# Routed feed-forward tiles shared by pairs of token groups, in an adaptive-layernorm block with attention and eight experts

### What does this kernel compute?

```python
mod = (silu(c) @ wmod).reshape(16, 6, 1, 128)
sa, ca, ga, sb, cb, gb = (mod[:, i] for i in range(6))   # ga and gb are kept at 0.25 or more in size
h = layernorm(x) * (1 + ca) + sa
q = relu(h @ W_q.T + b_q); k = relu(h @ W_k.T + b_k); v = h @ W_v.T + b_v
A = sigmoid(h @ W_a.T + b_a)
wk = k * exp(cumsum(log(A + 1e-6), axis=1, reverse=True))
scores = where(tril, einsum('btd,bsd->bts', q, wk), 0)
x = x + ga * (einsum('bts,bsd->btd', scores, v) / (scores.sum(-1, keepdims=True) + 1e-6))
h = layernorm(x) * (1 + cb) + sb
w, idx = top_k(h @ Wg.T + bg, 2); w = softmax(w)
y = einsum('eth,eoh->eto', relu(einsum('td,ehd->eth', h, W1) + b1), W2) + b2   # for all experts
x = x + gb * einsum('eto,te->to', y, (one_hot(idx, 8) * w[..., None]).sum(1))
```

### What does the change do?

Group 0 keeps its own 15 tiles. Groups 1 and 2, 3 and 4, 5 and 6 share a set of 16 + 7 = 23 tiles. The first group of a pair is given slots as before; the second one's rows fill up the last tile of each expert and take further tiles behind all of the first group's. Both are scattered as soon as they are routed; the pair's units run in the two periods that follow the second one's scatter. So there are 84 routed units instead of 105: 8, 7, 12, 11, 12 and 11 in periods 2 to 7 (none in slot 2, none in slot 0 of periods 2 and 3), and 23 behind period 7. The slots of a second group take more steps on VectorE; the two slot buffers in DRAM, cleared at the start, grow from 16 to 24 tiles each; five groups instead of three are finished behind period 7, the last behind the last dense unit.

```diff
-CHUNKS = ((0,), (1,), (2,), (3,), (4,), (5,), (6,))
+CHUNKS = ((0,), (1, 2), (3, 4), (5, 6))
...
+TILE_STEPS = {g: sum(9 if o != CHUNKS[CHUNK_OF[o]][0] else 4 for o in range(g)) for g in CHUNK_OF}
+PASSED = [sum(3 if len(groups) == 2 else 1 for groups in CHUNKS[:c]) for c in range(len(CHUNKS))]
...
-PLAN = ((0, 0, 0, 0), (0, 0, 0, 0), *((4, 4, 4, 3),) * 6)
+PLAN = ((0, 0, 0, 0), (0, 0, 0, 0), (0, 4, 0, 4), (0, 4, 0, 3), (4, 4, 0, 4), (4, 4, 0, 3), (4, 4, 0, 4), (4, 4, 0, 3))
...
-STAGED_EARLY = (1, 2, 3, 4, 5, 6)
-GATHERS = ((), (), (), (0,), (1,), (2,), (3,), (4,), (5, 6))
-FINALS = {(4, 0): 0, (5, 0): 1, (6, 0): 2, (7, 0): 3}
-FINALS_BEHIND = {97: 4, 105: 5, 110: 6}
-BIAS_T, BIAS_MM = 96, 99
+STAGED_EARLY = (1, 2, 3)
+GATHERS = ((), (), (), (), (0,), (), (1,), (2,), (3, 4, 5, 6))
+FINALS = {(5, 0): 0, (7, 0): 1}
+FINALS_BEHIND = {62: 2, 76: 3, 85: 4, 89: 5, 91: 6}
+LEARNT = {1: 0, 3: 1, 5: 2, 7: 3}
+BIAS_T, BIAS_MM = 64, 67
...
@@ GpSimd
-            def scatter(c, first, last):
+            def scatter(g, first, last):
...
+                c = CHUNK_OF[g]
+                pool.wait_ge(h2_done, g + 1)
+                pool.wait_ge(slot_done, g + 1)
+                pool.wait_ge(cleared[c % 2], 16)
...
@@ ScalarE
             ffn(G, 0)
+            store_final(FINALS_BEHIND[len(UNITS) - 1])
...
@@ VectorE
-            def slots_of(c):
...
+            def slots_of(g):
+                c, half = CHUNK_OF[g], g % 2
+                second, n = g != CHUNKS[c][0], J * (CHUNKS[c].index(g) + 1)
+                dve.wait_ge(count_mm, g + 1)
+                total = bank_e[:, E * J:E * J + E]
+                ranks = bank_e[:, 0:E * J].rearrange("p (e j) -> p e j", e=E)
...
+                nc.vector.tensor_reduce(tiles_e[:, second, :], over[:, :, 0:n], AX.X, ALU.add).then_inc(tiles_step, 1)
+                dve.wait_ge(tiles_step, TILE_STEPS[g] + 2)
+                if not second:
...
+                    firsts = starts_e[:, 0, :].unsqueeze(2).to_broadcast([P, E, J])
+                else:
+                    nc.vector.tensor_tensor(added_e[:], tiles_e[:, 1, :], tiles_e[:, 0, :], ALU.subtract).then_inc(tiles_step, 1)
+                    nc.vector.scalar_tensor_tensor(out=past[:], in0=tiles_e[:, 0, :].unsqueeze(2).to_broadcast([P, E, J]),
+                                                   scalar=float(P), in1=ranks, op0=ALU.mult, op1=ALU.is_le).then_inc(tiles_step, 1)
+                    dve.wait_ge(tiles_step, TILE_STEPS[g] + 4)
+                    nc.vector.tensor_tensor_scan(ends_e[:, 1, :], ones_e[:], added_e[:], ends_e[:, 0, E - 1:E],
+                                                 ALU.mult, ALU.add).then_inc(tiles_step, 1)
+                    dve.wait_ge(tiles_step, TILE_STEPS[g] + 5)
+                    nc.vector.tensor_tensor(starts_e[:, 1, :], ends_e[:, 1, :], added_e[:], ALU.subtract).then_inc(tiles_step, 1)
+                    dve.wait_ge(tiles_step, TILE_STEPS[g] + 6)
+                    nc.vector.tensor_tensor(jump_e[:], starts_e[:, 1, :], ends_e[:, 0, :], ALU.subtract).then_inc(tiles_step, 1)
+                    dve.wait_ge(tiles_step, TILE_STEPS[g] + 7)
+                    nc.vector.tensor_tensor(past[:], past[:], jump_e[:].unsqueeze(2).to_broadcast([P, E, J]), ALU.mult).then_inc(tiles_step, 1)
+                    dve.wait_ge(tiles_step, TILE_STEPS[g] + 8)
+                    nc.vector.tensor_tensor(past[:], past[:], starts_e[:, 0, :].unsqueeze(2).to_broadcast([P, E, J]), ALU.add).then_inc(tiles_step, 1)
+                    dve.wait_ge(tiles_step, TILE_STEPS[g] + 9)
+                    firsts = past[:]
+                nc.vector.scalar_tensor_tensor(out=spot[:], in0=firsts, scalar=float(P), in1=ranks, op0=ALU.mult,
+                                               op1=ALU.add).then_inc(spot_done, 1)
...
+            def experts_of(c):
...
+                nc.vector.tensor_reduce(among[:, 0:n], passed[:, 0:n], AX.XY, ALU.add).then_inc(passed_done, 1)
+                dve.wait_ge(passed_done, PASSED[c] + 3)
...
+                    nc.vector.tensor_tensor(tile_expert[:, c, 0:n], among[:, 0:n], behind[:, 0:n], ALU.add).then_inc(experts_known, 1)
...
-                elif p == CHUNKS[CHUNK_OF[p]][-1]:
-                    slots_of(CHUNK_OF[p])
                 else:
-                    count_of(p)
+                    slots_of(p)
+                    if p == CHUNKS[CHUNK_OF[p]][-1]:
+                        experts_of(CHUNK_OF[p])
...
@@ TensorE
+                    pe.wait_ge(slot_done, g)
...
-                if p:
-                    learn_experts(p - 1, slice(0, 2 * Q))
+                if p in LEARNT:
+                    learn_experts(LEARNT[p], slice(0, 2 * Q))
```

More of the change, by code:

```diff
@@ L216, in adaln_block @@
         share = sb("share", [P, G, K, J])
-        count = sb("count", [P, 2, E, J])
         over = sb("over", [P, E, MAX_GROUPS * J])
-        tiles_e = sb("tiles_e", [P, E])
-        ends_e = sb("ends_e", [P, E])
-        starts_e = sb("starts_e", [P, E])
+        tiles_e = sb("tiles_e", [P, 2, E])
+        ends_e = sb("ends_e", [P, 2, E])
+        starts_e = sb("starts_e", [P, 2, E])
+        added_e = sb("added_e", [P, E])
+        jump_e = sb("jump_e", [P, E])
+        past = sb("past", [P, E, J])
         spot = sb("spot", [P, E, J])
@@ L224, in adaln_block @@
         slot = sb("slot", [P, G, J, K], U32)
-        passed = sb("passed", [1, MAX_TILES, E - 1])
+        passed = sb("passed", [1, MAX_TILES, 2, E - 1])
+        behind = sb("behind", [1, MAX_TILES])
+        among = sb("among", [1, MAX_TILES])
         tile_expert = sb("tile_expert", [1, len(CHUNKS), MAX_TILES], I32)
@@ L272, in adaln_block @@
             "logits_mm logits_done top_done gap_done shares_done place_done chosen_done onehot_done")
-        member_done, so_far_done, count_mm, count_done, tiles_step, spot_done, spot_k_done, slot_done, passed_done = sems(
-            "member_done so_far_done count_mm count_done tiles_step spot_done spot_k_done slot_done passed_done")
+        member_done, so_far_done, count_mm, tiles_step, spot_done, spot_k_done, slot_done, passed_done = sems(
+            "member_done so_far_done count_mm tiles_step spot_done spot_k_done slot_done passed_done")
         experts_known = sem("experts_known")
@@ L426, in rstd_of_x2 @@
                 nc.gpsimd.tensor_tensor(rstd[:], var_eps[:], half_power[:], ALU.pow).then_inc(rstd2, 1)
-            def scatter(c, first, last):
[L430 to L439, removed]
+            def scatter(g, first, last):
[3 more added lines that the diff above has]
+                pool.wait_ge(cleared[c % 2], 16)
+                if c >= 2:
+                    for q, quad in enumerate(QUADS):
+                        if quad.chunk == c - 2:
+                            pool.wait_ge(x_loaded[q % RING], 16 * (q // RING + 1))
+                for j, k in [(j, k) for j in range(J) for k in range(K)][first:last]:
                     nc.gpsimd.indirect_dma_start(
@@ L458, in _ @@
             for p in range(G):
-                ended = [c for c, groups in enumerate(CHUNKS) if groups[-1] == p - 1]
-                for c in ended:
-                    scatter(c, 0, J)
+                if p:
+                    scatter(p - 1, 0, J)
                 rstd_of_x2(p)
-                for c in ended:
-                    scatter(c, J, J + K)
+                if p:
+                    scatter(p - 1, J, J + K)
                 if p + 2 < G:
                     rstd_of_in(p + 2)
-                for c in ended:
-                    scatter(c, J + K, None)
+                if p:
+                    scatter(p - 1, J + K, K * J)
                 for g in GATHERS[p]:
@@ L728, in route @@
                                              ALU.mult, ALU.add).then_inc(so_far_done, 1)
-            def slots_of(c):
-                groups, n = CHUNKS[c], J * len(CHUNKS[c])
-                dve.wait_ge(count_mm, groups[-1] + 1)
+            def slots_of(g):
+                c, half = CHUNK_OF[g], g % 2
+                second, n = g != CHUNKS[c][0], J * (CHUNKS[c].index(g) + 1)
+                dve.wait_ge(count_mm, g + 1)
                 total = bank_e[:, E * J:E * J + E]
+                ranks = bank_e[:, 0:E * J].rearrange("p (e j) -> p e j", e=E)
@@ L735, in slots_of @@
                 nc.vector.tensor_tensor(over[:, :, 0:n], total.unsqueeze(2).to_broadcast([P, E, n]),
                                         full_tiles[:, 0:n].unsqueeze(1).to_broadcast([P, E, n]), ALU.is_gt).then_inc(tiles_step, 1)
[L737 to L755, removed]
@@ L756, in slots_of @@
-                nc.vector.tensor_tensor(passed[:, 0:TILES[c], :], tile_no[:, 0:TILES[c]].unsqueeze(2).to_broadcast([1, TILES[c], E - 1]),
-                                        ends_e[0:1, 0:E - 1].unsqueeze(1).to_broadcast([1, TILES[c], E - 1]),
-                                        ALU.is_ge).then_inc(passed_done, 1)
-                dve.wait_ge(passed_done, c + 1)
```

(50 more changed lines are left out.)

### What did one profiled run look like?

How to read it: one execution, slowest core, us unless ns; L and a number is a source line. 1 busy time by engine, 2 the same in 40 slices (tenths; PEclk the granted TensorE clock), 3 DMA queues, 4 the chain that set the end, 5 groups by cost and what they waited for, 6 DMA issues and landing times.

```text
span 280.0 us, 5428 instructions
## 1 busy us (share of the span) xinstructions
PE 240.3 (86%) x1689; PEld 204.3 (73%) x1689; DVE 156.2 (56%) x657; ACT 147.0 (53%) x397; POOL 132.4 (47%) x150
## 2 busy tenths in 40 slices
PE   5878797869989998997899789997797789999982
PEld 5455686758887887786878687887686689867762
DVE  2685878784439534965486737643660303453364
ACT  2213442445765575566556664774377347563530
POOL 6100218554404576557645773775477407217200
PEclk9599999999999999999999999999999959999999
DMA  6599914198298429944994399459746953323011
GB/s 180 192 280 349 352 34 153 40 307 282 73 332 261 152 79 284 348 149 119 325 307 148 85 314 335 162 166 325 255 154 208 327 190 84 105 75 81 24 39 37
DMA packets 61067, 53.99 MB, mean 193 GB/s; under 512 B 5080, under 2 KB 56944, under 8 KB 61040
## 3 DMA queue, kind: packets, MB, share of 16 engines
q1 hardware_dynamic: 52640, 43.72, 48.0%
q0 software_dynamic: 3584, 7.35, 9.0%
q10 hardware_dynamic: 4816, 2.58, 3.5%
HBM read 18.12 MB, written 14.76 MB: 117 GB/s over the span
## 4 chain that ended last, share of the span: by engine, by line
PE 57%; DVE 17%; ACT 12%; issue 5%; DMA 3%; POOL 3%; SPq 1%; ACTq 0%; DVEq 0%; POOLq 0%
PE y L954 20%; PE hidden L954 17%; PE bank_b L954 6%; PE bank_e L954 4%; ACT relu L554 3%; ACT h2T L489 3%; ACT xn L511 3%; PE bank_a L954 2%; PE bank_c L1079 2%; DVE yq L795 2%; PE bank_d L1019 2%; POOL h_slots L440 1%; DMA xg<-h_slots 1%; PE bank_d L954 1%; DVE part L813 1%
## 5 line engine op out<-in xcount | busy, mean ns | idle before, releaser
L954 PE MATMUL y<-wall,relu 128*128 (+1 forms) x508 | 79.6, 286 | 12.6 <-ACT relu L554 11.2
L954 PEld LDWEIGHTS y<-wall,relu 128*128 128x128 f32 x508 | 66.3, 192 | 24.9 <-ACT relu L554 16.1
L554 ACT ACTIVATE relu<-hidden,wst 128x128 f32<-128x128 f32 x210 | 65.3, 369 | 36.0 <-PE hidden L954 35.8
L440 POOL DMA_INDIRECT h_slots<-h,slot x56 | 58.5, 1045 | 53.1 <-issue 53.1
L452 POOL DMA_INDIRECT yg<-y_slots,slot x56 | 53.5, 955 | 36.9 <-issue 16.5
L954 PE MATMUL hidden<-xgT,wst 128*128 128x128 f32 x420 | 64.5, 279 | 0.9 <-issue 0.9
L954 PEld LDWEIGHTS hidden<-xgT,wst 128*128 128x128 f32 x420 | 56.0, 195 | 1.6 <-issue 1.5
L795 DVE TENSOR_TENSOR yq<-y,wst 128x512 f32<-128x512 f32 (+1 forms) x26 | 16.9, 651 | 61.6 <-PE y L954 61.6
L426 POOL TENSOR_TENSOR rstd<-var_eps,half_power 128x4 f32<-128x4 f32 x8 | 8.3, 1040 | 23.1 <-DVE var_eps L627 23.1
L511 ACT ACTIVATE xn<-x_all,shift,rstd 128x128 f32<-128x128 f32 x32 | 13.1, 483 | 8.6 <-DVE shift L695 6.1
L561 ACT ACTIVATE relu<-hidden,column_data 128x512 f32<-128x512 f32 x16 | 10.9, 686 | 12.4 <-PE hidden L954 12.4
(11 more groups left out here) (145 smaller groups left out, 371.0 us busy)
## 6 DMA issues: line engine op xcount, KB each, us to landing
wst<-wall SPq DMA_DIRECT2D x105, 193.0 KB
xg<-h_slots SPq DMA_DIRECT2D x21, 256.0 KB, 3.5
y_slots<-yq SPq DMA_DIRECT2D x21, 256.0 KB
x_all<-x_dram SPq DMA_DIRECT2D x8, 256.0 KB, 6.9
h_slots<-zeros SPq DMA_DIRECT2D x2, 1024.0 KB, 9.2
rows<-gate_rows SPq DMA_DIRECT2D x8, 256.0 KB, 7.3
out_dram<-x_all ACTq DMA_DIRECT2D x7, 256.0 KB, 2.3
xg<-h_slots SPq DMA_DIRECT2D x7, 192.0 KB, 4.1
```

The source lines that it names most:

```text
L440: nc.gpsimd.indirect_dma_start(h_slots[c % 2], bass.IndirectOffsetOnAxis(ap=slot[:, g, j, k:k + 1], axis=0), h2[:, g % 4, j, :], None).the ...
L554: last = nc.scalar.activation(relu[:, u % 2, hb, 0:P], ps[:, hb * P:(hb + 1) * P], ACT.Relu, bias=staged[:, hb:hb + 1])
L954: return nc.tensor.matmul(dst, lhsT, rhs, start=start, stop=stop)
```

### What were the times without the change?

| | before |
|---|---|
| time, median of 3 | 284.9 us (284.51 to 285.05) |
| profiled execution: its own time | 281.77 us |
| profiled execution: span | 280.0 us |
| busy: TensorE / VectorE / ScalarE / GpSimd | 86% / 56% / 53% / 47% of the span |
| granted TensorE clock, mean | 0.976 of full speed |
| chain that ended last: PE / DVE / ACT / issue | 57% / 17% / 12% / 5% |
| units: routed, dense | 105, 8 |

### What was expected?

TensorE was taken to bound the periods, down to a floor of 18.4 us. About -30.5 us saved and +16 given back made -14.5 to -16 us: 269.5 us, 8 times in 10 between 263 and 276.

### Faster or slower?

Change in run time: -5.2%.

The changed kernel takes 270.66 us (median of 4 runs, 268.38 to 275.31) against 284.75 us: a ratio of 0.948, 95% interval 0.942 to 0.954, 14.1 us faster. One of the four runs, 275.31 us, ran at a lower granted clock (0.921 against 0.951 to 0.952) and is not in the ratio. The profiled execution took 270.74 us with a span of 268.5 us. TensorE is busy for 227.8 us instead of 240.3; its mean granted clock is 0.952 instead of 0.976.

The account below looks back on a forecast made before the run.

Parts of the forecast that it names:

- TensorE bounds the periods: Where the change acts, TensorE sets the period length; a unit costs 1.01 us, about 1.1 with its transposes.
- Periods 2 and 3: Lose 7 and 8 units, about 7.5 us each, down to 20.5 us, just above the floor.
- The periods save 30.5 us in sum: Periods 1 to 7 together get about 30.5 us shorter, as 29 units leave periods 2 to 7.
- Period 1: Loses some 1.5 us, because it no longer ends on the first load of routed rows.
- Periods 4 to 7: Lose 3 or 4 units each, about 3.5 us each, since empty slot 2 shows the wait for modulated rows.
- 8 units more behind period 7: The stretch behind period 7 takes 8 more units at 1.1 us, giving back 9 us.
- a wait for group 2: Group 2 is finished behind unit 62, right behind its gather; ScalarE stalls there, about +2 us.
- a clock of 0.85 that stays: The stretch behind period 7, 22.1 us before, keeps its granted clock of 0.85.
- Five more slot steps in three periods: Three second groups add five dependent steps of 0.2 us each, +3 us, about half hidden.
- The last additions ahead of the last dense sums: On VectorE the last group's additions now stand ahead of the last dense sums, +2.5 us.
- Larger buffers to clear: At the kernel's start, clearing the larger buffers costs +1 us.
- The other side: Rows scattered and loaded late keep every period's length; about 299 us; held unlikely, slower given 0.03.

### Why was the prediction right, and where its sum was not?

The prediction said 269.5 us, by the TensorE time of 21 units; 270.66 us was measured. The main cause is shown: **the kernel gets faster because about 20 tiles of routed work are gone. For the full gain the gathers, the indirect DMAs by which GpSimd brings a group's results back, also have to move later, and the changed program moves them.** Taking 20 units out of the kernel before, with nothing shared, and each gather one period later gave 268.2 us, a ratio of 0.946 (0.938 to 0.953), as much as the change (0.947 and 0.948). Taking the 20 units out alone gave 0.975; moving the gathers alone gave 1.012. The sharing is what makes the tiles dispensable for any input; a speed of its own is not seen. That gathers left in place would have held back the changed kernel too was not tried; its trace points that way, as the last results of group 0 are stored only at 110.19 us, in period 4, and a gather in period 3 would have had to wait for them.

- **TensorE bounds the periods, at about 1 us for a unit.** Right where nothing else came in. Periods 2 and 3 lost 6.75 and 7.4 us with 7 and 8 units fewer, 0.96 and 0.92 us each. When matmuls of 19.7 us were added to the changed kernel on TensorE alone, its trace grew by 6.5 us from period 1 on, about half of the gain; six waits of 1.11 us took up 6.7 us of the rest. Adding the weight copies of 22 units instead cost 2.2 us in the trace. What the relus and the stores of the units cost besides was not tried.
- **The periods save 30.5 us in sum.** Too much: it was 24.7 us, with 3.55 us of waits for slots in it that the prediction counted apart. Period 1 gave 1.6 us where 1.5 was expected. Periods 4 to 7, reckoned at 3.5 us each, gave 2.0, 3.0, 2.4 and 1.7. Two more terms were not in the sum: a wait of 1.06 us for routed rows in period 4, behind the short period 3 (it was gone when added matmuls made period 3 1.3 us longer), and a granted clock of 0.94, 0.93 and 0.93 in periods 4 to 6 (1.00 before). With idle transposes in TensorE's waits that clock returned to 1.00 and the three periods became 2.4 us shorter.
- **8 units more behind period 7 cost 9 us, and a wait for group 2 adds 2 us, at a clock of 0.85 that stays.** The units and the wait were right, the clock was not: the stretch took 31.3 us against 22.1, 9.2 more. TensorE waited for ScalarE's relus by 0.52, 0.81 and, for group 3, 1.62 us. The low clock had moved ahead of the stretch (0.98 in it now), so that its first three units took 5.1 us instead of 7.3, which hid about 2 us of the 11.
- **Five more slot steps in three periods, 3 us, half of it hidden.** The size was right, the hiding was not: TensorE waited 0.71, 0.70 and 2.14 us for the slots, at the start of periods 3, 5 and 7.
- **The last additions ahead of the last dense sums, 2.5 us.** It was 1.5 us: the stretch from the first dense unit to the end went from 34.8 to 36.35 us, and TensorE waited 1.44 us for VectorE near its end. That the place of the last additions makes this wait is not shown: the kernel with 20 units fewer and later gathers, whose last additions stand two units from the end as before, waited 1.44 us too.
- **Larger buffers to clear, 1 us.** Nothing: in an execution of the changed kernel with the same clock at the start, period 1 began at 40.06 us, against 40.19 before.
- **The other side, 299 us, by rows that are scattered and loaded too late.** It did not come (the 16 us given back would make it 301), but its mechanism was near. With 20 units out and the gathers left where they were, the store of a group's last results fell behind a later group's load in SyncE's queue, a gather waited 5.92 us for it on GpSimd and held up the scatters and the `rstd` behind it, and period 4 grew to 30.2 us, above the 28.8 of before. The prediction looked at TensorE's chain and not at the order in these queues.

So the total was met by luck, because two errors stood against each other. The periods, slot steps taken in, were to save 29 us and saved 24.7; the stretches behind them and the clearing were to cost 14.5 us and cost 10.7 (9.2 and 1.5). Its terms add up to -14.5 us; the 269.5 us took 0.9 us more off than they give. The sum of the stages is -14.0 us, near the 14.1 of the times. The profiled execution shows 11.5 us only because its clock was lower at the start (42.66 us to period 1 against 40.19), which the second profile of the same kernel doesn't have.

By the Trainium skill ("TensorE: Matmul & The Clock Gate", Terms) the penalty of a throttled stretch is about its time times one minus the clock's share. From the granted clock of periods 4 to 6 that makes an estimate of 5.2 us; 2.4 us came back when idle transposes in TensorE's waits brought that clock to 1.00. Why it was less is not shown.

### What carries over to other kernels?

A tile taken off the bounding engine is worth its price there only as long as what the other in-order queues hold still comes in time. Here a store in SyncE's queue stood a fixed number of quads (four tiles loaded and stored together) behind the work; with fewer quads in a period it came too late, and a gather that waited for it held up all that stood behind it on GpSimd. So ask for each wait in such a queue whether what it waits for moves with the shorter period, and move it at the same time: one period later for the gathers brought 268.2 us instead of 276.75. Test a large structural change by its parts: fewer units, the moved gathers and both together told in three runs what the trace of the whole could not. When a schedule is recut, look at groups that share a bank and are cut by it: 85 units in an order that cuts quads ran no faster than 105 with whole ones (283.85 us), though that the cutting did it is read from waits in the trace only.

### What did the runs show of the hardware that was not expected?

- The same first stage took 40.06 to 44.71 us as the granted clock between 18 and 30 us went from 1.00 to 0.50 in the profiled executions. The changed kernel's own two profiles differ by 2.6 us there. The Trainium skill ("TensorE: Matmul & The Clock Gate", What's actually happening) says that at a kernel's start the point at which the clock rises varies from run to run. Here the place of a low stretch varies: it lay at 6 to 18 us in the profile of before (0.72) and at 18 to 30 us in the first one of after (0.73).
- A mean clock of 0.93 to 0.94, by an estimate from it about an eighth of the time at the lower level, cost 0.7 to 0.9 us in each of periods 4 to 6, while TensorE was granted 1.00 in periods 2 and 3 with waits of the same 1.11 us.
- Indirect DMAs leave GpSimd one every 1.25 us, 0.94 to 0.96 us busy and 0.30 us apart, for 128 rows of 512 bytes; 16 of them take 20 us of a period of 25. With the rows there in time this still fitted: with 20 units out and later gathers, periods of 24.5 to 27.1 us held it. The Trainium skill ("DMA: Bandwidth & Descriptors", Latency and other measured facts) gives about 1 us to the first byte on this path, for the descriptors that GpSimd writes itself; that is a latency and not a pitch, and the 0.94 to 0.96 us busy lie near it.
